# Two-layer transformer with routed experts on one core: rows and results in DRAM by partition, four gathers ahead, result loads between weight loads

**Profiler page.** How to read it: one execution, slowest core, us unless ns; L and a number is a source line. 1 busy time by engine, 2 the same in 40 slices (tenths; PEclk the granted TensorE clock), 3 DMA queues, 4 the chain that set the end, 5 groups by cost and what they waited for, 6 DMA issues and landing times.

```text
span 939.6 us, 17564 instructions
## 1 busy us (share of the span) xinstructions
PE 781.7 (83%) x5680; PEld 686.8 (73%) x5681; DVE 525.9 (56%) x1520; ACT 339.7 (36%) x757; POOL 410.5 (44%) x407
## 2 busy tenths in 40 slices
PE   4999977998998899689878775398898799799990
PEld 2676745885888798576778775378898788799990
DVE  4556667744654644266743648867456556644443
ACT  2324523452434333144454333235464342112221
POOL 2102120104426464376524662446247556466752
PEclk9999999999999999899899998599999999899995
DMA  8000012002325454741224455323246565787755
GB/s 296 1 1 1 1 45 61 8 24 64 94 77 152 144 158 117 244 140 52 85 63 120 122 140 150 91 60 118 83 131 201 159 207 183 243 257 233 238 158 140
DMA packets 89820, 114.19 MB, mean 122 GB/s; under 512 B 10896, under 2 KB 64016, under 8 KB 89360
## 3 DMA queue, kind: packets, MB, share of 16 engines
q1 hardware_dynamic: 79760, 92.75, 32.5%
q0 software_dynamic: 9984, 20.47, 7.9%
HBM read 96.66 MB, written 16.52 MB: 120 GB/s over the span
## 4 chain that ended last, share of the span: by engine, by line
PE 60%; DVE 17%; DMA 8%; ACT 5%; POOL 4%; issue 4%; SPq 1%; DVEq 0%; POOLq 0%; ACTq 0%
PE PS L799 18%; PE PS L791 8%; PE PS L917 5%; PE PS L893 5%; PE PS L906 3%; DMA tile_x<-rows,token_at 3%; PE PS L864 3%; PE PS L930 3%; PE PS L965 2%; DMA home<-tile_y,home_at 2%; DMA normedT<-home 2%; DVE stats L1473 2%; POOL rstd L671 2%; POOL home L660 2%; DVE X L1786 1%
## 5 line engine op out<-in xcount | busy, mean ns | idle before, releaser
L799 PE MATMUL PS<-tile_xT,weights_mem 128*128 128x128 f32 x2184 | 294.4, 281 | 26.2 <-DVE hidT L1455 10.5
L799 PEld LDWEIGHTS PS<-tile_xT,weights_mem 128*128 128x128 f32 x2184 | 275.2, 197 | 35.5 <-issue 14.6
L660 POOL DMA_INDIRECT home<-tile_y,home_at x156 | 158.1, 1013 | 236.8 <-ACT tile_y L1203 182.0
L640 POOL DMA_INDIRECT tile_x<-rows,token_at x156 | 158.2, 1014 | 120.9 <-DVE home_at L1632 55.1
L1455 DVE TENSOR_TENSOR hidT<-act_g,PS 128x512 f32<-128x512 f32 (+1 forms) x140 | 87.2, 623 | 122.8 <-PE PS L799 94.5
L791 PE MATMUL PS<-expert_mem,hidT 128*128 x1092 | 153.3, 281 | 2.5 <-ACT tile_y L1203 1.1
L791 PEld LDWEIGHTS PS<-expert_mem,hidT 128*128 128x128 f32 x1092 | 137.7, 196 | 6.2 <-issue 5.3
L1214 ACT ACTIVATE act_g<-PS 128x512 f32<-128x512 f32 (+1 forms) x140 | 76.8, 549 | 173.7 <-PE PS L799 173.1
L1203 ACT ACTIVATE tile_y<-PS 128x128 f32<-128x128 f32 x117 | 32.5, 278 | 120.3 <-PE PS L791 117.9
L1203 ACT ACTIVATE attention_mem<-PS 128x512 f32<-128x512 f32 (+4 forms) x62 | 38.0, 621 | 87.6 <-PE PS L906 48.5
L917 PEld LDWEIGHTS PS<-attention_mem 128*128 128x128 f32 x512 | 61.9, 196 | 7.3 <-issue 5.4
(11 more groups left out here) (245 smaller groups left out, 1085.9 us busy)
## 6 DMA issues: line engine op xcount, KB each, us to landing
weights_mem<-in_wg SPq DMA_DIRECT2D x78, 256.0 KB
weights_mem<-in_wu SPq DMA_DIRECT2D x78, 256.0 KB
weights_mem<-in_wg SPq DMA_DIRECT2D x78, 176.0 KB
weights_mem<-in_wu SPq DMA_DIRECT2D x78, 176.0 KB
rows<-routed SPq DMA_DIRECT2D x4, 1024.0 KB, 5.8
normedT<-home SPq DMA_DIRECT2D x16, 256.0 KB, 4.1
routed<-home SPq DMA_DIRECT2D x16, 256.0 KB, 5.1
tile_x<-rows,token_at POOLq DMA_INDIRECT x156
```

The source lines that it names most:

```text
L640: pool.indirect_dma_start(tile_x[:, t % X_BUFS, :], None, rows[l][g], bass.IndirectOffsetOnAxis(ap=token_at[:, n % 2, t:t + 1], axis=0)).t ...
L660: pool.indirect_dma_start(home[l][g], bass.IndirectOffsetOnAxis(ap=home_at[:, n % 2, t:t + 1], axis=0), tile_y[:, t % Y_BUFS, :], None).th ...
L799: mm = nc.tensor.matmul(bank(tile_banks(alone, c % 2)[m], j * P, (j + 1) * P), weights_mem[:, c % W_BUFS, m, j * P:(j + 1) * P], tile_xT[: ...
```

**Timings so far.**

| | before |
|---|---|
| median of three runs | 938.86 us (934.81 to 944.33) |
| profiled execution | 941.67 us, span 939.6 us |
| PE busy | 781.7 us (83%) |
| DVE busy | 525.9 us (56%) |
| ACT busy | 339.7 us (36%) |
| POOL busy | 410.5 us (44%) |
| mean granted clock of TensorE, share of full speed | 0.942 |
| queue of the plain DMAs, share of 16 engines | 32.5% |
| queue of the gathers and scatters, share of 16 engines | 7.9% |

**Computes.**

```python
x = x + _L0_attn_ref(_layernorm(x), ...)      # rotary attention, 1024 x 1024 per batch
x = x + _L0_ffn_ref(_layernorm(x), ...)       # top 2 of 8 experts, width 352, and a shared expert
x = x + _L1_attn_ref(_layernorm(x), ...)      # compressed, selected and windowed branches
x = x + _L1_ffn_ref(_layernorm(x), ...)       # top 2 of 8 experts, width 512
...
# layer 0, experts
top_v, top_i = jax.lax.top_k(x @ gate_w, 2)
top_p = jax.nn.softmax(top_v, axis=-1)
combine = jnp.zeros((T, E), x.dtype).at[jnp.arange(T)[:, None], top_i].add(top_p)
d = jnp.einsum('tei,eih->teh', jax.nn.silu(x @ Wg[e]) * (x @ Wu[e]), Wd)
expert_out = jnp.einsum('te,teh->th', combine, d)
...
# layer 1, experts
for e in range(E):
    h = jax.nn.silu(x @ w1[e].T) * (x @ w3[e].T)
    out = out + wte[:, e:e + 1] * (h @ w2[e].T)
```

**Patch.** The row of token (tile i, partition p) in `rows` and in the result areas of `home` is p * 16 + i in place of i * 128 + p, so that a partition's 16 rows of 512 bytes lie side by side. The store of `rows` and the loads of results are written for that order, and `tables`, which turns sorted places into row numbers, computes the new numbers with one more operation in its chain. GpSimd gathers four tiles ahead of a group's first step and not three, and in each step sends the tile's result first and then gathers tile s+4, where it gathered tile s+3 and then sent the result. The result loads of the last group but one, which all stood ahead of the first weight load of the last group's steps, are issued one chunk in each of steps 1 to 4, ahead of the weight loads of that step. No byte more or less is moved.

```diff
--- before.py
+++ after.py
@@ -141,7 +141,7 @@
         "minus_half": np.full((P, GT), -0.5),
         "token_no": 1 + p[:, None],
 
-        "padding": np.arange(EXPERT_TILES)[None, :] * P + p[:, None] - (SLOTS - 1),
+        "padding": np.arange(EXPERT_TILES)[None, :] * P + p[:, None] - (SLOTS - GT),
         "cos": np.concatenate([cos, cos]),
         "sin": np.concatenate([-sin, sin]),
     }
@@ -529,23 +529,24 @@
 
             def store_rows(l, g):
                 normalised(sp, routed_done, GT * (GROUPS * l + g + 1))
-                sp.dma_start(rows[l][g].rearrange("(i p) d -> p i d", p=P), routed[:]).then_inc(rows_stored, 16)
-
-            def results(l, g):
-
-                for u in range(Y_BUFS):
-                    sp.wait_ge(tile_sent[u], 16 * buffer_before(l, g + 1, u))
+                sp.dma_start(rows[l][g].rearrange("(p i) d -> p i d", p=P), routed[:]).then_inc(rows_stored, 16)
+
+            def results(l, g, of=range(GT // HOME_TILES)):
+
+                if 0 in of:
+                    for u in range(Y_BUFS):
+                        sp.wait_ge(tile_sent[u], 16 * buffer_before(l, g + 1, u))
                 last = min(GROUPS * l + g + 1, 2 * GROUPS - 1)
-                for c in range(GT // HOME_TILES):
+                for c in of:
                     at_least(sp, combined[c], 2 * (GROUPS * l + g))
                     if c == GT // HOME_TILES // 2:
 
                         sp.wait_ge(rows_stored, 16 * (last + 1))
                         sp.wait_ge(lnT_ready[1], 4 * (last + 1))
                     for k in range(2):
-                        row = SLOTS + k * GTOK + c * HOME_TILES * P
-                        sp.dma_start(back[c][:, k], home[l][g][row:row + HOME_TILES * P, :].rearrange("(i p) d -> p i d", p=P)
-                                     ).then_inc(home_loaded[c], 16)
+                        row = SLOTS + k * GTOK
+                        choice = home[l][g][row:row + GTOK, :].rearrange("(p i) d -> p i d", p=P)
+                        sp.dma_start(back[c][:, k], choice[:, c * HOME_TILES:(c + 1) * HOME_TILES, :]).then_inc(home_loaded[c], 16)
 
             def stored(g):
                 for c in range(GT // HOME_TILES):
@@ -609,8 +610,9 @@
                     tiles(f"routing{k}")
                 tiles.next(max(0, EXPERT_TILES - W_BUFS + 1 - tiles.s))
                 first_weights(*divmod(GROUPS * l + beside + 1, GROUPS))
-            results(1, 0)
             for s in range(-1, EXPERT_TILES):
+                if 1 <= s <= GT // HOME_TILES:
+                    results(1, 0, [s - 1])
                 step(1, 1, s)
                 if s == LOOP_FROM + X_BUFS:
                     stored(0)
@@ -644,7 +646,7 @@
 
                 pool.wait_ge(tables_done, GROUPS * l + g + 1)
                 pool.wait_ge(rows_stored, 16 * (GROUPS * l + g + 1))
-                for t in range(X_BUFS - 1):
+                for t in range(X_BUFS):
                     gather(l, g, t)
 
             def step(l, g, s):
@@ -652,13 +654,13 @@
                 n, before = GROUPS * l + g, tiles_before(l, g)
                 if s == -1 and n == 0:
                     first_tiles(l, g)
-                if s >= 0 and s + X_BUFS - 1 < EXPERT_TILES:
-                    gather(l, g, s + X_BUFS - 1)
                 if s >= 1:
                     t = s - 1
                     pool.wait_ge(down_done, before + t + 1)
                     pool.indirect_dma_start(home[l][g], bass.IndirectOffsetOnAxis(ap=home_at[:, n % 2, t:t + 1], axis=0),
                                             tile_y[:, t % Y_BUFS, :], None).then_inc(tile_sent[t % Y_BUFS], 16)
+                if s >= 0 and s + X_BUFS < EXPERT_TILES:
+                    gather(l, g, s + X_BUFS)
 
             own_step = Ticks(pool, pool_step)
             deviations = [Count() for _ in range(2)]
@@ -1622,14 +1624,15 @@
 
                 n = GROUPS * l + g
                 dve.wait_ge(tables_ready, 2 * (n + 1))
-                then(vec.tensor_copy(number_at[:], bank(b, 0, EXPERT_TILES)))
-                then(vec.scalar_tensor_tensor(number_at[:], bank(b, EXPERT_TILES, 2 * EXPERT_TILES), float(P), number_at[:], ALU.mult, ALU.add))
-                then(vec.tensor_scalar(later[:], number_at[:], float(GTOK), float(GTOK), ALU.is_gt, ALU.mult))
-                on(vec.tensor_scalar(empty[:], number_at[:], 0.0, None, ALU.is_equal))
-                then(vec.tensor_tensor(later[:], number_at[:], later[:], ALU.subtract))
-                on(vec.tensor_scalar(token_at[:, n % 2], later[:], -1.0, 0.0, ALU.add, ALU.max))
+                then(vec.tensor_copy(number_at[:], bank(b, EXPERT_TILES, 2 * EXPERT_TILES)))
+                then(vec.tensor_scalar(later[:], number_at[:], float(GT), float(GT), ALU.is_ge, ALU.mult))
+                then(vec.scalar_tensor_tensor(number_at[:], bank(b, 0, EXPERT_TILES), float(GT), number_at[:], ALU.mult, ALU.add))
+                then(vec.tensor_tensor(number_at[:], number_at[:], later[:], ALU.subtract))
+                on(vec.tensor_scalar(token_at[:, n % 2], number_at[:], -float(GT), 0.0, ALU.add, ALU.max))
+                on(vec.scalar_tensor_tensor(later[:], later[:], float(P), number_at[:], ALU.mult, ALU.add))
+                then(vec.tensor_scalar(empty[:], number_at[:], 0.0, None, ALU.is_equal))
                 then(vec.tensor_tensor(empty[:], empty[:], con("padding"), ALU.mult))
-                vec.scalar_tensor_tensor(home_at[:, n % 2], number_at[:], float(SLOTS - 1), empty[:], ALU.add, ALU.add).then_inc(tables_done, 1)
+                vec.scalar_tensor_tensor(home_at[:, n % 2], later[:], float(SLOTS - GT), empty[:], ALU.add, ALU.add).then_inc(tables_done, 1)
 
 
             def neg_row_max(b, t, alone):
```

**Outcome.** Change in run time: -0.68%.

| | before | after |
|---|---|---|
| median, 20 runs each | 945.34 us | 937.43 us (931.39 to 945.12) |
| ratio, with its 95% interval | 1 | 0.9932 (0.9909 to 0.9955) |
| span of the profiled execution | 939.6 us | 937.6 us |
| TensorE's waits for gathered tiles | 18.3 us | 14.7 us |
| packets of the DMA queues | 89820 | 69852 |

The kernel is faster by 0.7%, about 6.4 us of 945. That is inside the range given, and little over half of the 10.9 us forecast; the larger chance, 0.56, was put on a gain of more than 1%. (The 938.86 us that stands ahead of the prediction was the median of three runs; the ratio goes by the 20.

The account below looks back on a forecast made before the run. The prediction took TensorE to bound the kernel where expert tiles run, at 2.79 us a tile in the last group. Gains of 7 + 3 + 3 less 2 made 11 us: 938.9 - 11 = 928 us, range 915 to 940.

Parts of the forecast that it names:

- in steady running GpSimd's order is the same before and after: GpSimd between steps: result, then next gather, as before; only gathers no longer sit behind work between steps, such as powers.
- one tile more in hand: Expert tiles: a fourth gathered tile ends most of TensorE's 18.3 us idle in 12 waits; counted as 7 us.
- a single chunk of result loads ahead of the last group's first weight load: Border into last group: 6.9 us before the weight load's issue; some 4 us back, less 1.25 us extra gather, 3 net.
- result loads in pieces of 2 KB and not 512 bytes: Load on the end chain (5.30 us) and two opening layer-1 attentions: 1 us won on each, 3 us.
- The 2 us for the extra operation in the tables and the extra gathers: Cost term: the tables' added operation and the extra gather at other group borders lose about 2 us.
- The rival that the earlier gathers would put scatters and weight loads later: Group borders: new waits in GpSimd's and DMA queues' order outweigh gains, about 945 us; slower by over 1% given 0.09.

**Why the gathers gave half of what was forecast.**

**Main cause.** The change gained 0.68%, about 6.4 us, where 11 were forecast. It left most of TensorE's waits for gathered tiles standing, 14.7 of 18.3 us, because it asked for four tiles ahead and also moved the gather behind the step's result. GpSimd takes its instructions in order and waits at the result for TensorE's product and for the copy of it. In the kernel after, its idle time ahead of results is above all this (us in total, times, longest):

```profile
POOL home L660 <- ACT tile_y L1205: 199.5, 71, 11.1
```

The order takes back the tile that the depth gives. The gain that did come is, by the parts timed alone, the moved result loads (0.57%) and the gathers (0.46%). TensorE's waits go in the main by how far GpSimd has asked when it stands at the result:

| asked for, at the wait for the result of tile s-1 | kernel | TensorE's waits for gathered tiles | ratio to the kernel before |
|---|---|---|---|
| up to tile s+2 | three ahead, gather behind | 74.6 us | 1.0856 |
| up to tile s+3 | before (three ahead, gather first) | 18.3 us | 1 |
| up to tile s+3 | four ahead, gather behind, nothing else | 9.7 us | 0.9954 |
| up to tile s+3 | the change | 14.7 us | 0.9932 |
| up to tile s+4 | four ahead, gather first, nothing else | 4.8 us | 0.9915 |
| up to tile s+4 | the change with the gather first | 4.6 us | 0.9794 |

Two more traces show how much the waits scatter at one depth: they were 16.0 us with the new layout alone and 17.6 us with the result loads moved alone, both with the gathers as before, and 14.7 and 9.7 us in two kernels with the same gathers as the change. The three depths still stand apart: 74.6 us, 9.7 to 18.3 us, and under 5 us.

With only the order of the two put the other way, the changed kernel took 926.33 us, ratio 0.9794 (0.9752 to 0.9837), where the change itself has 0.9932 (0.9909 to 0.9955): the order costs the change about 1.4%. In the kernel before, without the other parts, four ahead measured 0.9954 with the gather behind the result and 0.9915 with the gather first, which the intervals do not quite part; so its price is shown in the changed kernel, and how much of it needs the moved loads beside it is open.

**That in steady running GpSimd's order is the same before and after: right, and not thought through.** The sequence result, gather, result, gather with four buffers is the same instructions in the same order. So the change could only act where GpSimd has other work between two steps. The prediction named such work, the powers of the layer norms, and then priced the gathers as if one more tile were in hand everywhere.

**That one tile more in hand would end most of TensorE's 18.3 us of waits and give 7 us: this step failed.** The waits fell to 14.7 us, by 3.6. With the gather part alone they fell to 9.7 us and the kernel gained 0.46% (0.15 to 0.77), about 4 us; 7 us is near the upper end of that interval, so it is the tile in hand that is refuted more surely than the 7 us. The forecast needed the count of tiles asked for at GpSimd's wait, which is the same before and after. For a tile that really is in hand the 7 us were not too much: with the gather first and four ahead, nothing else changed, the kernel gained 0.85% (0.49 to 1.21), about 8 us.

**What the move costs GpSimd's other work was left out of the sum.** Where a power of the layer norm follows a step, the gather now stands right ahead of it. Around 418 us the statistics it needs are ready at 418.55 us before (VectorE's last one starts at 417.91 and takes 0.64), and GpSimd starts at 420.05, behind a result. In the kernel before, GpSimd's instructions there (start, us, what, idle before) are:

```profile
419.04 0.99 POOL L660 DMA_INDIRECT home<-tile_y,home_at  x1 [0.30 <-issue]
420.05 0.27 POOL L670 TENSOR_SCALAR rstd<-mean_var 128x8 f32<-128x8 f32 x1
```

In the kernel after the statistics are ready at 419.93 us, and a result and a gather go first:

```profile
420.41 0.98 POOL L660 DMA_INDIRECT home<-tile_y,home_at  x1 [0.30 <-issue]
421.70 0.96 POOL L642 DMA_INDIRECT tile_x<-rows,token_at  x1 [0.31 <-issue]
422.69 0.26 POOL L672 TENSOR_SCALAR rstd<-mean_var 128x8 f32<-128x8 f32 x1
```

The power is 2.76 us behind its statistics and was 1.50 us behind; the 1.26 us more are the gather and its gap. With the changed kernel's gather put first it is 1.51 us behind again (412.28 to 413.79). Over the whole span, VectorE's waits for the powers are, before and then after:

```profile
DVE neg_mean L1489 <- POOL rstd L671: 3.2, 6, 0.8
```

```profile
DVE neg_mean L1491 <- POOL rstd L673: 8.3, 10, 2.0
```

With the gather first they are 10.5 us, and that kernel's time is the best of all. So this delay is real, but it isn't what separates those two kernels.

**That a single chunk of result loads ahead of the last group's first weight load would give back some 4 us, 3 us after an extra gather: right.** TensorE's wait of 5.9 us for weights is gone, and from the result loads of layer 1's first group to those of the last are 115.7 us in place of 118.9, 3.2 less. The extra gather, 0.94 us and a gap of 0.31, stands ahead of that stretch, in the chain of waits, as forecast. With only the loads moved, in the old layout and without the extra gather, the wait fell to 0.7 us, the stretch to 114.4 us, and the kernel gained 0.57% (0.28 to 0.87), about 5.4 us.

**That result loads in pieces of 2 KB and not 512 bytes would be 1 us shorter each, 3 us in all: too much.** The load on the chain at the end took 5.61 us and had taken 5.30; from the first result load to the end of the span are 19.5 us against 20.2. The pieces of 512 bytes landed as fast as those of 2 KB do: with the layout alone the last group's loads into `normedT` land in a median of 4.5 us, and in 3.9 us before, and the first weighing starts 4.50 us after the first issue, and 4.10 us before. What the larger pieces shorten is the issue of the later loads (the eight take 3.6 us with the layout alone and 5.8 before), which are not on the chain in full. With the layout alone the ratio was 0.9981 (0.9947 to 1.0015). The Trainium skill, "DMA: Bandwidth & Descriptors", section Specifications, puts the smallest transfer that runs at line rate at 512 bytes. The landing times here agree with that row in that the 2 KB pieces landed no sooner.

**The sum.** Forecast 7 + 3 + 3 - 2 = 11 us, measured 0.68%, 6.4 us. Of the terms, the moved loads are worth at least what they were given, the layout is not told from nothing, and the gathers alone bring some 4 us. The 2 us for the extra operation in the tables and the extra gathers were not timed by themselves. The three parts timed alone add to 1.2%, some 11.5 us, where the change has 0.7% (0.45 to 0.91). That this sum is near the forecast is luck: its terms are not those of the forecast. With an interval of about 0.3% on each part, that they hinder one another is not shown, and why the change has some 5 us less than this sum stays open. The rival that the earlier gathers would put scatters and weight loads later and make the kernel slower by some 6 us did not come about in the change; the powers above show its mechanism at 1.26 us at that place.

**What to carry to other kernels.**

Count a prefetch's depth at the place where the issuing engine blocks, not by the number of buffers: an issue that stands behind a blocking wait is one step less deep than one ahead of it, and "one more ahead, but behind the wait" is the same sequence again. When an engine issues both a request that is ready and a result that is still awaited, put the request first; at the one place looked at, it also left the way free for the power that follows the result (1.51 us behind its statistics and not 2.76). Eight result loads ahead of weights that TensorE needed at once were worth cutting into chunks between them: 0.57% here.

**What was not expected of the hardware.**

How steep the price of depth is. With the gather of the kernel before moved behind the result, one tile less in hand, the kernel was 8.6% slower; with one tile more it was 0.85% faster. In the slower kernel TensorE waits 74.6 us for gathered tiles in place of 18.3. That is not all of the 85 us by which its profiled span is longer: TensorE's busy time for the same 5680 matmuls is 815.5 us and was 781.7, at a mean granted clock of 0.923 of full speed and not 0.942, so its work also took longer. A gather there takes 3.86 us from its issue on GpSimd to TensorE's use in the chain of waits, in the last group, whose tiles come every 2.79 us in the kernel before when nothing waits. This gather was issued 1.27 us behind the result (937.45 and 936.18 us), and TensorE stood idle for 1.30 us ahead of using it.
